# Residual rows formed by accumulating transfers onto bias rows

**Profiler page.** The page is one execution under the profiler, slowest core; times in us unless marked ns, Lnnn a source line. Parts: engine busy times, 40 slices in busy tenths (PEclk is TensorE's granted clock), DMA queues, the critical chain, the costliest instruction groups (busy, mean ns, idle before and its releaser), DMA issues.

```text
span 252.3 us, 2561 instructions; the slowest of 8 cores (246.3 to 252.3 us)
## 1 busy us (share of the span) xinstructions
PE 222.4 (88%) x990; PEld 172.8 (68%) x990; DVE 149.6 (59%) x204; ACT 107.2 (43%) x100; POOL 33.9 (13%) x19
## 2 busy tenths in 40 slices
PE   0194699999799999999999999999999996997685
PEld 0063488878588788788788777887887874783343
DVE  0000837288878246478879898624151733799963
ACT  2444387684563556914905571103131100684110
POOL 0000000010344033124000000000010010009900
PEclk9997599999998889999999999999999999999979
DMA  6999950815799726154153100000002030470044
GB/s 101 281 291 346 270 225 19 255 70 168 179 303 375 312 49 207 79 166 116 51 169 108 58 0 0 3 0 0 0 6 80 1 95 4 133 289 0 0 167 169
DMA packets 10240, 32.44 MB, mean 129 GB/s; under 512 B 1520, under 2 KB 2032, under 8 KB 10224
## 3 DMA queue, kind: packets, MB, share of 16 engines
q1 hardware_dynamic: 9936, 31.11, 39.1%
q0 software_dynamic: 288, 1.11, 1.5%
HBM read 30.12 MB, written 2.10 MB: 128 GB/s over the span
## 4 chain that ended last, share of the span: by engine, by line
PE 75%; DVE 10%; DMA 7%; SPq 4%; issue 2%; ACT 1%; DVEq 0%
PE h_ps L427 40%; PE h_ps L504 12%; DMA w_land<-in_W 7%; PE h_ps L440 5%; PE side L420 4%; PE h_ps L636 3%; DVE q L1053 3%; DVE h_own L1051 2%; PE h_ps L575 1%; DVE tok_max L840 1%; SPq L301 1%; PE side L427 1%; DVE w_lo L857 1%; SPq L305 1%; DVE sq L845 1%
## 5 line engine op out<-in xcount | busy, mean ns | idle before, releaser
L427 PE MATMUL h_ps<-w_hi,x_hi 128*128 128x512 f32 x496 | 125.1, 404 | 14.4 <-ACT w_hi L685 14.4
L427 PEld LDWEIGHTS h_ps<-w_hi,x_hi 128*128 128x128 f32 x496 | 95.8, 194 | 35.4 <-issue 15.5
L840 DVE TENSOR_REDUCE tok_max<-h_ps 128x1 f32<-128x1024 f32 x27 | 32.8, 1222 | 31.8 <-PE h_ps L440 31.7
L667 ACT ACTIVATE x_hi<-x_land_even 128x1024 fp32r<-128x1024 f32 x16 | 16.6, 1056 | 19.8 <-DMA x_land_even<-in_x_t 17.0
L674 ACT ACTIVATE sq<-x_land_odd 128x2048 bf16<-128x2048 f32 x8 | 15.2, 1905 | 21.4 <-DVE sq_sum L846 21.3
L364 POOL TENSOR_TENSOR w_sq_sum<-w_sq_sum,w_sq 128x1152 bf16<-128x1152 bf16 x7 | 17.9, 2563 | 45.8 <-ACT w_sq L680 45.8
L420 PE MATMUL side<-x_hi,a_hi 128*128 128x512 f32 x64 | 19.3, 431 | 3.7 <-ACT a_hi L697 3.7
L674 ACT ACTIVATE sq<-x_land_even 128x2048 bf16<-128x2048 f32 x8 | 15.2, 1906 | 15.4 <-DVE sq_sum L846 15.4
L440 PE MATMUL h_ps<-b_hi,xa_hi 128*128 128x512 f32 x62 | 19.3, 395 | 1.8 <-DVE xa_hi L820 1.8
L504 PE MATMUL h_ps<-w_hi,x_lo 128*128 128x512 f32 x64 | 17.1, 401 | 2.2 <-issue 2.2
L667 ACT ACTIVATE x_hi<-x_land_odd 128x1024 fp32r<-128x1024 f32 x16 | 16.1, 1051 | 5.3 <-DMA x_land_odd<-in_x_t 3.4
(11 more groups left out here) (143 smaller groups left out, 224.0 us busy)
## 6 DMA issues: line engine op xcount, KB each, us to landing
x_land_even<-in_x_t SPq DMA_DIRECT2D x16, 512.0 KB, 6.0
x_land_odd<-in_x_t SPq DMA_DIRECT2D x16, 512.0 KB, 5.2
w_land<-in_W SPq DMA_DIRECT2D x8, 512.0 KB, 16.9
weight_f<-in_weight SPq DMA_DIRECT2D x8, 512.0 KB, 9.6
res<-in_x_rows SPq DMA_DIRECT2D x4, 512.0 KB, 6.0
out<-res SPq DMA_DIRECT2D x7, 256.0 KB, 2.5
a_land<-in_A SPq DMA_DIRECT2D x1, 512.0 KB, 13.9
b_land<-in_B SPq DMA_DIRECT2D x1, 512.0 KB, 19.3
```

What stands on the lines that cost most here:

```text
L427: nc.tensor.matmul(ps[:, hs], x_hi[:, c % 2, k, tok(j)], w_hi[:, k, hs], start=k == 0, stop=False)
L667: nc.scalar.activation(x_hi[:, c % 2, 2 * p:2 * p + 2, :], x_land[c % 2][:, 2 * p:2 * p + 2, :], ACT.Copy).then_inc(x_hi_ready, 1)
L840: nc.vector.tensor_reduce(tok_max[:, n:n + 1], h, AX.X, ALU.max, apply_absolute_value=True).then_inc(screened, 1)
```

**Timings so far.**

| | before |
|---|---|
| time, median of 3 runs | 251.16 us (250.46 to 251.59) |
| span of the profiled execution, slowest core | 252.3 us |
| spans of the 8 cores | 246.3 to 252.3 us |
| mean granted TensorE clock, median of die 0 / die 1 | 0.962 / 0.962 |
| busy: PE / DVE / ACT / POOL | 88% / 59% / 43% / 13% |
| L384 on POOL (`res<-res,bias_sb`), x4 | 12.4 us, 3121 ns each |
| L1053 on the chain that ended last | 3% |

**Task.**

```python
def cond(x, W, A, Bm, scalings, idx):        # 32 sequences of 128 tokens, 1024 features
    H = einsum('btd,od->bto', x, W)
    xa = einsum('btd,brd->btr', x, A[idx])
    return H + einsum('btr,bor->bto', xa, Bm[idx]) * scalings[idx][:, None, None]

def ffn(h, weight, bias):
    x_scale = max|h| / (448 * 0.8)
    w_scale = max(max|h|, max|weight|) / (448 * 0.8)
    out = einsum('bsd,od->bso', fp8_quant_dequant(h, x_scale), fp8_quant_dequant(weight, w_scale))
    return out + bias

out = x + ffn(cond(x, ...), weight, bias)     # float32
```

**Patch.** The bias rows are loaded straight into each of the four `res` tiles by SyncE. GpSimd then waits for each tile's bias and issues a transfer that reads the rows of x from HBM and adds them onto the tile. The tile `bias_sb` goes away, and each residual tile has a semaphore of its own.

```diff
--- before.py
+++ after.py
@@ -145,7 +145,6 @@
     q = at("q", 184, [P, PER_CHUNK, D], bf16)
     q_t = at("q_t", 132, [P, PER_CHUNK, KT, P], bf16)
     res = [at(f"res_{j}", kib, [P, D], f32) for j, kib in enumerate((128, 140, 192, 196))]
-    bias_sb = at("bias_sb", 180, [P, D], f32)
 
     top = [202.0]
 
@@ -263,7 +262,7 @@
     q_turned, q_t_ready, out_done, out_ready, stored = (
         sem("q_turned"), sem("q_t_ready"), sem("out_done"), sem("out_ready"), sem("stored"))
     res_landed = [sem(f"res_landed_{j}") for j in range(PER_CHUNK)]
-    bias_landed, res_ready = sem("bias_landed"), sem("res_ready")
+    res_ready = [sem(f"res_ready_{j}") for j in range(PER_CHUNK)]
 
     def use_no(n):
 
@@ -341,9 +340,7 @@
 
             sp.wait_ge(scales_ready, 1)
             for j in range(PER_CHUNK):
-                row = OWN * N + j * SEQ
-                sp.dma_start(res[j][:, :], x_rows[row:row + SEQ, :]).then_inc(res_landed[j], 16)
-            sp.dma_start(bias_sb[:, :], bias).then_inc(bias_landed, 16)
+                sp.dma_start(res[j][:, :], bias).then_inc(res_landed[j], 16)
             for j in range(PER_CHUNK):
                 for n, part, _ in out_parts(j):
                     sp.wait_ge(out_ready, 2 * j + n + 1)
@@ -378,10 +375,11 @@
                                          ).then_inc(cand_w_landed, 16)
 
 
-            pool.wait_ge(bias_landed, 16)
             for j in range(PER_CHUNK):
+                row = OWN * N + j * SEQ
                 pool.wait_ge(res_landed[j], 16)
-                nc.gpsimd.tensor_tensor(res[j][:, :], res[j][:, :], bias_sb[:, :], ALU.add).then_inc(res_ready, 1)
+                nc.gpsimd.dma_start(res[j][:, :], x_rows[row:row + SEQ, :],
+                                    accum_op=ALU.add).then_inc(res_ready[j], 16)
 
         @blk.tensor
         def _(pe):
@@ -1082,7 +1080,7 @@
 
 
             for j in range(PER_CHUNK):
-                dve.wait_ge(res_ready, j + 1)
+                dve.wait_ge(res_ready[j], 16)
                 for n, part, ps in out_parts(j):
                     dve.wait_ge(out_done, 2 * j + n + 1)
                     nc.vector.scalar_tensor_tensor(res[j][:, part], ps, rescale[:, 0:1], res[j][:, part],
```

**Estimate beforehand.** The prediction took the last sequence's turn on TensorE, delayed by VectorE's slowed quantising passes, to bound the end. Moving it from 240.4 to 236.0 takes 4.4 from 251.2, giving 246.8; it predicted 246.9 us, 8 in 10 between 245.7 and 250.0.

**Outcome.** New time over old: 0.9754, so faster.

| | before | after |
|---|---|---|
| time, median | 251.16 us (5 runs, 250.46 to 251.59) | 245.83 us (5 runs, 244.05 to 247.39) |
| ratio after / before | | 0.9754 (95% interval 0.9718 to 0.9791) |
| span of the profiled execution | 252.3 us | 243.9 us (its own time 245.83 us) |
| spans of the 8 cores | 246.3 to 252.3 us | 237.4 to 243.9 us |

The ratio leaves out two of the five executions of the changed kernel, in which some cores ran at a lower TensorE clock. By the ratio the change takes 6.2 us off (5.2 to 7.1).

The account below looks back on a forecast made before the run.

Parts of the forecast that it names:

- The additions slow the passes, and the slow passes and not the residual's readiness set the last turn: Kernel's end: VectorE quantising passes take 3.25 us beside GpSimd's additions, 1.22 without; this slowdown sets the last turn at 240.43.
- New stretch from scale to fourth turn: Kernel's end, after the change: from 216.17 us, the scale, to the last sequence's turn on TensorE at 236.0, 19.8 us.
- The change takes off 4.4 us: Whole kernel: the last turn moves from 240.4 to 236.0 us, so 4.4 us should come off the time.
- the move of the third turn: TensorE near the end: third sequence quantised by 230.56 + 1.22 = 231.8 us instead of turning at 233.87, 2.1 us earlier.
- the distance from the third to the fourth turn: TensorE near the end: a 0.62 us turn and sixteen products of 3.62 lie between, 4.2 us; 2.4 us less than before.
- What follows the fourth turn stays as long: Behind the last turn: TensorE's products follow and take as long as before, so no gain or loss there.
- The accumulating transfers land in time: Four transfers replacing the additions, 4.3 us each like a gather, end by 244.1 even in sequence; needed from 236 to about 245.
- the suspicion that each costs double: Accumulating transfers also read what they add to, so each might take twice the gather's 4.3 us; part of the slower case.
- The rival of slower time, landings one by one at 8.6 us each up to 261 us: Transfers at the end take twice 4.3 us, one by one, last landing 261.3, time about 263 us; slower by over 0.5%: 0.09.

**Why the prediction was right in its mechanism and short in its size.**

**The main cause** is that GpSimd's four bias additions slowed VectorE's quantising passes, on which everything behind hangs. A pass (one VectorE operation of `quantise_h`) took 1.22 us alone and 3.25 to 3.36 us beside additions; with the additions gone, all eight passes of a core take 1.22, the stretch from the scale (VectorE's `inv_magic`) to the issue of the last store falls to 28.7 us from 33.9 or 34.5 (two profiles of the kernel before) on average over the cores, and the time by 6.2 us (5.2 to 7.1). With four similar additions put back, on a tile that nothing else reads, 3.9 us came back; with ten memsets in their place, nothing did. With the bias left out altogether the kernel was no different from the changed one (ratios to before 0.9703 and 0.9754, intervals overlapping). A turn, below, is TensorE's transposition of one quantised sequence; each core has four.

Point by point:

- *The additions slow the passes, and the slow passes and not the residual's readiness set the last turn.* Right, and shown by putting back additions on another tile: nothing waits for those, and yet 3.9 us came back.
- *New stretch from scale to fourth turn.* Forecast 19.8 us (216.17 to 236.0), with 4.2 us between the last two turns. Measured 20.3 on average (19.05 to 20.8), with 4.14 between the turns on every core. Right within half a microsecond; the rest lies ahead of the first turn.
- *The change takes off 4.4 us.* Here the prediction failed, in the size of one term above all: the move of the third turn. It was put at 2.1 us (233.87 to 231.8) from core 5 alone, and of the two passes of the third sequence only the second was shortened in it, from 3.25 to 1.22 us. The first was slowed too, but on core 5 only to 1.57 us. It started at 228.95, about half a microsecond before GpSimd's first addition ended (2.52 us from 226.92); on the other cores of the same profile it took up to 3.13 us. Over all cores the third turn moved by 2.8 us (3.3 against the second profile of before). The other term, the distance from the third to the fourth turn, was right: 2.4 us forecast, 2.3 measured (2.0 against the second profile). So the stretch from the scale to the fourth turn shrank by 5.2 us, not 4.4. Core 5 had the shortest such stretch of the eight, 24.3 us beside up to 26.8; it ended last because its scale came last, 3.5 us behind the mean, which has nothing to do with the additions.
- *What follows the fourth turn stays as long* (a term put at nothing). From the fourth turn to the issue of the last store took 8.43 us after the change. It took the same in the second profile of before, but 9.05 on average on the page of before and 9.97 on core 5, where the 32 products took 7.39 us after a wait, beside 6.22 at full clock. This effect of the clock varies from one execution to the next, and is worth 0 to 0.6 us on average. With it the terms add up to 5.3 to 5.8 us.
- *The accumulating transfers land in time.* Right, though a landing took twice the 4.3 us that was assumed from a gather: 8.3 us (median). They move 210 GB/s with the DMA engines full, where plain loads before reached 405 GB/s (core 5, 219 to 223 us; 340 to 355 on core 7) with the engines as full. So the suspicion that each costs double was about right; but they overlap, and on the slowest core the first was not needed before 233.5 us. No core waited for one.
- *The rival of slower time, landings one by one at 8.6 us each up to 261 us.* Did not come: on the slowest core the first was issued at 218.9 us and the last at 223.9, and all were over by 233.5.

The range, 245.7 to 250.0 us, had nearly all its room on the side of a smaller gain, for the transfers, and next to none for a larger one.

Was TensorE's clock part of the gain? In the kernel before it fell to its lower level, 1.2 of 2.4 GHz, behind some of the waits (0.50 granted on core 7 from 230 to 234 us, after a wait of 3.1 us), and after the change it stays at 1.00 from the third turn on. With the clock held up by filling products in two ways the time of the old kernel did not fall (ratios 0.9983 and 1.0028, intervals of 0.4 to 0.5% to each side). But with the filling ahead of the third turn alone VectorE's last addition ended 0.2 to 0.8 us earlier behind the scale than in the two profiles of before, and a later issue of the last store, for a reason not found, took about as much back. So a clock share of up to about a microsecond stays possible, and no run shows it in the time. Where within the interval of 5.2 to 7.1 us the true gain lies, beyond the 5.3 to 5.8 of the stretches, also stays open.

The Trainium skill, page "SBUF — State Buffer", section "Who interferes with whom", says that a VectorE instruction with two SBUF inputs contends with a GpSimd instruction that reads SBUF and not with one that only writes it, and that with at most one SBUF input, outside VectorE's two-port modes, it does not contend with GpSimd. The traces agree in all three parts: passes with two SBUF inputs took 3.25 us beside additions and 1.23 beside memsets, and the correction L945, which reads PSUM and SBUF, took 1.23 us in the midst of GpSimd's additions (core 5 at 227.81, core 3 of the second profile at 224.80).

**What to carry to other kernels.**

A GpSimd elementwise operation that itself has plenty of time can still cost several microseconds, as the four additions did here, if VectorE reads two SBUF tiles beside it on the critical chain: look for a VectorE operation whose duration changes between equal instances. Moving such an addition into the DMA is worth it where the DMA engines have room and the landing has several microseconds to spare. And size a gain over all cores, in stretches counted from a common event; the core that ends last may be last for another reason and show the effect at its smallest.

**What the runs showed of the hardware.**

- Transfers that add onto SBUF ran at 210 GB/s with the DMA engines full, against 405 GB/s (core 5) and 340 to 355 (core 7) for plain loads of equal shape. A 512 KB transfer took 8.3 us (median) from issue to landing with others in flight; its issue kept GpSimd for 0.84 to 0.98 us on the slowest core, and a VectorE pass that began beside such an issue (222.67 us) was not slowed (1.22 us).
- How much a pass is slowed depends on the addition beside it: 3.25 us beside additions of two different tiles, 2.80 beside additions of a tile to itself. The additions were slowed as well: 2.4 us for the first of core 4, which began just ahead of a pass, and 3.3 for the next.
- TensorE's clock fell behind waits on some cores and not on others: in the products behind the fourth turn, three cores of eight on the page of the kernel before (0.53 granted on core 5 from 240 to 243 us), none in its second profile, and one with the filling products (mean 0.76 over 236 to 243 us).
